# Gate and up low-rank products as three fp32r passes, later down weights, gate turns between base products

## The diff under test

The low-rank products of gate and up are written as three fp32r passes, like the base products. The low-rank activations (`low`) and each block's low-rank weights (`b_f`) are split into a high part (ScalarE, in the place of `w_d`) and a low part (VectorE, in the place of the source). Block f+1's weights are split at the head of the work on block f, on both engines. The down weights `w_d` are loaded once gate and up are done. In the last layer the transposes of the gates stand between base products. New semaphores are left out of the diff.

```diff
@@ -315,6 +315,15 @@
         wd_lo = sb(splits, "wd_lo", [P, 2, HID], F32R)
         act_hi = sb(splits, "act_hi", [P, 3, NTOK], F32R)
         splits.close()
+        ranks = ExitStack()
+        sb(ranks, "gap9", [P, TILES * HID + 2 * GROUPS * F + 2 * KT * P + 256 + KT * TOK + FT * TOK + GROUPS * FT * P])
+        low_hi = sb(ranks, "low_hi", [P, 2, TOK], F32R)
+        b_hi = sb(ranks, "b_hi", [P, 2, GROUPS, 2, P], F32R)
+        sb(ranks, "gap10", [P, FT * HID - 2 * TOK - 4 * GROUPS * P])
+        low_lo = sb(ranks, "low_lo", [P, 2, TOK], F32R)
+        sb(ranks, "gap11", [P, 2 * KT * P + GTOK + 2 * E3 + 648])
+        b_lo = sb(ranks, "b_lo", [P, 2, GROUPS, 2, P], F32R)
+        ranks.close()
         splits2 = ExitStack()
         sb(splits2, "gap7", [P, TILES * HID])
         w2_lo = sb(splits2, "w2_lo", [P, KT, HID], F32R)
@@ -633,8 +646,6 @@
             spread_f(0, 0, P)
             spread_f(1, 1, P)
 
-            sp.dma_start(w_d[:], t["w_d"]).then_inc(wd_in, 16)
-
             def load_a_d(h):
                 with sp.Fori(0, GROUPS // 2) as g:
                     for j, r in enumerate(adapters(g * SEQ_PER_GROUP + h * (B // 2), SEQ_PER_GROUP, 15)):
@@ -677,6 +688,8 @@
             next_f(9, 1, P)
             next_f(FT - 1, 0, FLAST)
             load_a2(1)
+            sp.wait_ge(gu_done, 4 * FT)
+            sp.dma_start(w_d[:], t["w_d"]).then_inc(wd_in, 16)
 
             for j in range(2):
                 sp.wait_ge(bf_in[j], 16 * ((FT + 1 - j) // 2))
@@ -874,12 +887,16 @@
                                 pe.wait_ge(x_lo_made, KT * n + k + 1)
                             nc.tensor.matmul(o, w_f_hi[w][:, k, 0:m], x_lo[:, k, cols], start=False, stop=False)
                         if n == 0 and w == 0:
-                            pe.wait_ge(bf_in[j], 16 * (pair + 1))
+                            pe.wait_ge(b_lo_made, f + 1)
                         if isinstance(pair, int) and f == 0:
-                            pe.wait_ge(low_made, 2 * n + w + 1)
+                            pe.wait_ge(low_lo_made, 2 * n + w + 1)
                         for g in range(2 * n, 2 * n + 2):
-                            last = nc.tensor.matmul(o[:, GTOK * (g % 2):GTOK * (g % 2) + GTOK], b_f[:, j, g, w, 0:m],
-                                                    low[:, w, GTOK * g:GTOK * (g + 1)], start=False, stop=(g == 2 * n + 1))
+                            part = o[:, GTOK * (g % 2):GTOK * (g % 2) + GTOK]
+                            toks = slice(GTOK * g, GTOK * (g + 1))
+                            nc.tensor.matmul(part, b_lo[:, j, g, w, 0:m], low_hi[:, w, toks], start=False, stop=False)
+                            nc.tensor.matmul(part, b_hi[:, j, g, w, 0:m], low_hi[:, w, toks], start=False, stop=False)
+                            last = nc.tensor.matmul(part, b_hi[:, j, g, w, 0:m], low_lo[:, w, toks], start=False,
+                                                    stop=(g == 2 * n + 1))
                         last.then_inc(gu_done, 1)
 
             gate_up(0, 0, P)
@@ -992,23 +1009,23 @@
                 nc.tensor.matmul(bank[:, tile % 4, :], hgT[:, tile, :], b3, start=False, stop=True).then_inc(lin3_done, 1)
 
 
-            for tile in range(4):
-                last_layer(tile)
-            for h in range(2):
+            def turn_gates(h):
                 pe.wait_ge(hg_made, 4 * (h + 1))
+                if h == 1:
+                    pe.wait_ge(hgt_made, 1)
                 for tile in range(4 * h, 4 * h + 4):
-                    if tile == 7:
-                        pe.wait_ge(hg_made, TILES)
                     last = nc.tensor.transpose(bank[:, 7, P * (tile % 4):P * (tile % 4) + P], hg[:, tile, :], ident[:])
                 last.then_inc(hg_turned, 1)
-                if h == 0:
-                    for tile in range(4):
-                        last_adapters(tile)
-                    last_layer(4)
-                    pe.wait_ge(hgt_made, 1)
+
+            for tile in range(3):
+                last_layer(tile)
+            turn_gates(0)
+            last_layer(3)
+            for tile in range(4):
+                last_adapters(tile)
+            turn_gates(1)
             for tile in range(4, TILES):
-                if tile > 4:
-                    last_layer(tile)
+                last_layer(tile)
                 last_adapters(tile)
 
 
@@ -1212,7 +1229,15 @@
                 nc.scalar.copy(w_f_hi[w][:].rearrange("p k m -> p (k m)"),
                                w_f[j][:, w].rearrange("p k m -> p (k m)")).then_inc(wf_hi_made, 1)
 
-            def silu(f, j, m, more=True):
+            def split_b(f, j, m=P):
+
+                act.wait_ge(bf_in[j], 16 * ((f - j) // 2 + 1) if isinstance(f, int) else 8 * (f - j) + 16)
+                nc.scalar.copy(b_hi[:, j, :, :, 0:m].rearrange("p g w m -> p (g w) m"),
+                               b_f[:, j, :, :, 0:m].rearrange("p g w m -> p (g w) m")).then_inc(b_hi_made, 1)
+
+            def silu(f, j, m, more=True, m_next=P):
+                if more:
+                    split_b(f + 1, 1 - j, m_next)
                 for n in range(2):
 
                     act.wait_ge(gu_done, 4 * f + 2 * n + 1)
@@ -1226,11 +1251,20 @@
 
             split_f(0, 0, 0)
             split_f(0, 0, 1)
+            for n in range(2):
+                for w in range(2):
+                    cols = slice(NTOK * n, NTOK * (n + 1))
+                    act.wait_ge(low_made, 2 * n + w + 1)
+                    nc.scalar.copy(low_hi[:, w, cols], low[:, w, cols]).then_inc(low_hi_made, 1)
+                if n == 0:
+                    split_b(0, 0)
             silu(0, 0, P)
             silu(1, 1, P)
-            with act.Fori(1, FT // 2) as i:
+            with act.Fori(1, FT // 2 - 1) as i:
                 silu(2 * i, 0, P)
                 silu(2 * i + 1, 1, P)
+            silu(FT - 3, 0, P)
+            silu(FT - 2, 1, P, m_next=FLAST)
             silu(FT - 1, 0, FLAST, more=False)
 
 
@@ -1549,6 +1583,14 @@
                                         ALU.subtract).then_inc(wf_lo_made, 1)
 
 
+            def split_b(f, j, m=P):
+
+                dve.wait_ge(b_hi_made, f + 1)
+                nc.vector.tensor_tensor(b_lo[:, j, :, :, 0:m].rearrange("p g w m -> p (g w) m"),
+                                        b_f[:, j, :, :, 0:m].rearrange("p g w m -> p (g w) m"),
+                                        b_hi[:, j, :, :, 0:m].rearrange("p g w m -> p (g w) m").bitcast(F32),
+                                        ALU.subtract).then_inc(b_lo_made, 1)
+
             split_f(0, 0, 0)
             for n in range(2):
                 dve.wait_ge(low_done, 2 * (n + 1))
@@ -1559,8 +1601,17 @@
                 for w in range(2):
                     keep_own(2 * n + w + 1, bank[:, 2 * w + n, :], low[:, w, NTOK * n:NTOK * (n + 1)], 0.5,
                              low_done, low_made)
-
-            def gate_times_up(f, j, m, more=True):
+                if n == 0:
+                    split_b(0, 0)
+                for w in range(2):
+                    cols = slice(NTOK * n, NTOK * (n + 1))
+                    dve.wait_ge(low_hi_made, 2 * n + w + 1)
+                    nc.vector.tensor_tensor(low_lo[:, w, cols], low[:, w, cols], low_hi[:, w, cols].bitcast(F32),
+                                            ALU.subtract).then_inc(low_lo_made, 1)
+
+            def gate_times_up(f, j, m, more=True, m_next=P):
+                if more:
+                    split_b(f + 1, 1 - j, m_next)
                 for n in range(2):
                     dve.wait_ge(gu_done, 4 * f + 2 * n + 2)
                     dve.wait_ge(silu_done, 2 * f + n + 1)
@@ -1571,9 +1622,11 @@
 
             gate_times_up(0, 0, P)
             gate_times_up(1, 1, P)
-            with dve.Fori(1, FT // 2) as i:
+            with dve.Fori(1, FT // 2 - 1) as i:
                 gate_times_up(2 * i, 0, P)
                 gate_times_up(2 * i + 1, 1, P)
+            gate_times_up(FT - 3, 0, P)
+            gate_times_up(FT - 2, 1, P, m_next=FLAST)
             gate_times_up(FT - 1, 0, FLAST, more=False)
 
             def split_part(j):
```

More of the change, by code:

```diff
@@ L444, in build @@
         low_made = sem("low_made")
+        low_hi_made = sem("low_hi_made")
+        low_lo_made = sem("low_lo_made")
+        b_hi_made = sem("b_hi_made")
+        b_lo_made = sem("b_lo_made")
         gu_done = sem("gu_done")
```

## The program it belongs to

```python
# layer 2: A, B of rank 16, one adapter per sequence
def lora_add(base, inp, A, B):
    t = jnp.einsum('bri,bni->bnr', A[0][ids], inp)
    return base + jnp.einsum('bor,bnr->bno', B[0][ids], t) * 0.5
gate = lora_add(x @ W_gate.T, x, A_gate, B_gate)      # 512 -> 1376
up   = lora_add(x @ W_up.T,   x, A_up,   B_up)
act  = silu(gate) * up
x    = x + lora_add(act @ W_down.T, act, A_down, B_down)
...
# layer 4: 8 experts of rank 16, the two best per token
h = jnp.einsum('btd,erd->bter', x, A)
x = x + (x @ W.T + 2.0 * jnp.einsum('bter,bte,eor->bto', h, gates, B))
```

## Baseline

| what | value |
|---|---|
| median of 3 runs | 1453.35 us (1452.24 to 1453.85) |
| the profiled execution | 1454.52 us, span 1452.6 us |
| TensorE busy | 1434.5 us, 99% of the span |
| VectorE, ScalarE busy | 1029.8 us (71%), 915.7 us (63%) |
| granted TensorE clock | 0.998 of full speed |
| copy of low-rank weights (`spread_f`), issue to landing | 5.5 us, 512 KB each |
| the down weights' load, issue to landing | 12.5 us, issued at 1118.76 |
| low-rank down products (L900) | 17.9 + 2.4 us of TensorE |
| ScalarE cast, VectorE subtraction, SiLU, of 128x512 | 0.62, 0.69, 0.60 us |

### Its profile

The page is one execution under the profiler, slowest core; times in us unless marked ns, Lnnn a source line. Parts: engine busy times, 40 slices in busy tenths (PEclk is TensorE's granted clock), DMA queues, the critical chain, the costliest instruction groups (busy, mean ns, idle before and its releaser), DMA issues.

```text
span 1452.6 us, 29355 instructions
## 1 busy us (share of the span) xinstructions
PE 1434.5 (99%) x8574; PEld 1237.6 (85%) x8574; DVE 1029.8 (71%) x2275; ACT 915.7 (63%) x2132; POOL 566.9 (39%) x567
## 2 busy tenths in 40 slices
PE   8999999999999999999999999999999999999998
PEld 6788888877899999999998998999998888888886
DVE  6788898859988888888899888888883221114743
ACT  5677777758977777777788777777773111113420
POOL 1677777744444444444444444444430000000000
PEclk9999999999999999999999999999999999999999
DMA  7334344578777777777899989777757534230001
GB/s 258 106 109 144 111 120 146 155 253 283 199 205 209 208 208 206 208 208 207 214 302 257 228 225 228 213 208 207 208 154 164 164 96 116 68 103 1 1 0 58
DMA packets 269722, 245.37 MB, mean 169 GB/s; under 512 B 38082, under 2 KB 237010, under 8 KB 266130
## 3 DMA queue, kind: packets, MB, share of 16 engines
q1 hardware_dynamic: 236946, 145.81, 36.1%
q0 software_dynamic: 30912, 88.45, 21.5%
q10 hardware_dynamic: 1728, 9.44, 1.7%
HBM read 210.59 MB, written 27.26 MB: 164 GB/s over the span
## 4 chain that ended last, share of the span: by engine, by line
PE 74%; issue 12%; POOL 7%; DMA 3%; DVE 2%; ACT 1%; ACTq 0%; POOLq 0%; DVEq 0%
PE o_ps L783 14%; PE pt_ps L763 7%; POOL rs L1743 5%; PE sc L752 4%; PE sc L754 4%; PE out_ps L800 4%; PE sc L753 4%; PE out_ps L802 4%; PE out_ps L801 4%; PE o_ps L789 4%; PE bank L871 3%; PE bank L875 3%; PE bank L867 3%; PE bank L881 3%; DMA q<-q_d 2%
## 5 line engine op out<-in xcount | busy, mean ns | idle before, releaser
L1757 POOL DMA_INDIRECT vc<-in_vcache,vrow x256 | 271.6, 1061 | 78.2 <-issue 78.2
L783 PEld LDWEIGHTS o_ps<-pT,vc 128*128 128x128 f32 x2048 | 266.5, 191 | 27.1 <-ACT pT L1097 6.8
L783 PE MATMUL o_ps<-pT,vc 128*128 128x128 f32 x2048 | 271.6, 275 | 3.2 <-ACT pT L1097 2.1
L1346 DVE CUSTOM_DVE_ANT_0 probs<-sc,mask 128x544 f32<-128x544 f32 x256 | 184.7, 721 | 93.0 <-PE sc L754 93.0
L1069 ACT ACTIVATE probs<-probs,rows 128x544 f32<-128x544 f32 x256 | 192.4, 751 | 46.2 <-DVE rows L1346 46.2
L1097 ACT COPY pT<-pt_ps 128x512 f32<-128x512 f32 x256 | 150.0, 586 | 103.1 <-PE pt_ps L763 102.2
L1368 DVE TENSOR_TENSOR kl<-kc,k_hi 128x544 fp32r<-128x544 f32 x256 | 184.5, 721 | 3.3 <-ACT k_hi L1082 3.3
L1755 POOL DMA_DIRECT2D vown<-v_d x64 | 47.6, 744 | 332.8 <-PE o_ps L789 332.8
L752 PE MATMUL sc<-k_hi,q_lo 128*128 128x256 f32 (+1 forms) x512 | 168.5, 329 | 4.1 <-DVE rows L1346 1.7
L1082 ACT CAST k_hi<-kc 128x544 fp32r<-128x544 f32 x256 | 162.8, 636 | 0.0
L718 PE MATMUL mm<-w_hi,xt_lo 128*128 128x512 f32 x384 | 159.1, 414 | 1.9 <-ACT w_hi L1027 1.9
(11 more groups left out here) (182 smaller groups left out, 2929.1 us busy)
## 6 DMA issues: line engine op xcount, KB each, us to landing
kc<-in_kcache SPq DMA_DIRECT2D x1024, 64.0 KB
q_d<-stage SPq DMA_DIRECT2D x64, 256.0 KB, 2.4
q<-q_d POOLq DMA_DIRECT2D x64, 256.0 KB, 4.8
w_raw<-in_wqkv SPq DMA_DIRECT2D x11, 1024.0 KB, 5.8
wo_raw<-in_wo ACTq DMA_DIRECT2D x8, 1024.0 KB, 8.7
w_f<-in_w_gu SPq DMA_DIRECT2D x11, 512.0 KB, 4.1
b_gu<-in_b_gu SPq DMA_DIRECT2D x32, 172.0 KB, 5.9
a_gu_raw<-b_gu SPq DMA_DIRECT2D x10, 512.0 KB, 5.5
```

What stands on the lines that cost most here:

```text
L783: last = nc.tensor.matmul(o_ps[:, u % 2, g * P:(g + 1) * P], vc[u % 2][:, c, D * g:D * g + D], pT[:, n % 2, c * P:(c + 1) * P], start=(g = ...
L1346: nc.vector.tensor_tensor_reduce(out=probs[:, n % 2, 0:KEYS], in0=sc[:, SC0:SC0 + KEYS], in1=mask[:], scale=-SCALE, scalar=BIG, op0=ALU.ad ...
L1757: nc.gpsimd.indirect_dma_start(out=vc[u % 2][:, i, :], out_offset=None, in_=t["vcache"], in_offset=bass.IndirectOffsetOnAxis(ap=vrow[:, u, ...
```

## Forecast, written ahead of the run

TensorE was taken to bound the kernel where the change acts. From 1453.35 us, minus 6.6 (gate and up), minus 1.4 (last layer), plus 4.2 (block 6 stall) gave 1449.6 us, range 1446.0 to 1453.0.

## Measured

New time over old: 0.9982, so close to no change.

| | before | after |
|---|---|---|
| median of 20 runs, us | 1453.26 (1450.79 to 1457.58) | 1451.13 (1447.41 to 1452.95) |
| profiled execution, span | 1454.52, 1452.6 | 1452.95, 1451.1 |
| gate and up stage in the trace (first base product to first down low-rank product) | 161.14 us | 159.84 us |
| from there to the last layer's first product | 130.66 us | 130.66 us |
| last layer, to the start of its last two adapter products | 31.23 us | 29.33 us |

The ratio of the times is 0.9982, interval 0.9974 to 0.9990: faster by 0.18%. The two touched stages fall by 1.30 and 1.90 us, 3.2 together; what lies between them takes the same time. In the profiled execution of after, gate and up also begin 1.80 us later, at 1127.09 instead of 1125.29, behind TensorE instructions that the change does not touch.

A forecast was written before the change was run, and what follows sets the result against it.

The forecast's parts named there:

- A unit falls from 3.66 to 3.51 us, 44 units save 6.6: Gate and up: per bank, six fp32r products (0.72 us) replace two fp32 products (0.87), saving 6.6 us over 44 banks.
- The 0.87 us for the old pair: Gate and up: time of the two plain fp32 low-rank products per bank, 3.66 us less 2.79 for twelve fp32r products.
- The copy for block 6 is issued late, ScalarE holds the weight split behind it, 4.2 us lost: Gate and up, block 6: copy queued behind 32 small loads lands about 1211, TensorE starts near 1213.3, not 1209.8; 4.2 lost.
- a second stumble: Gate and up, block 6: after starting near 1213.3 TensorE stumbles once more, 0.7 us, within the 4.2 lost.
- The two waits for the turned gates, 1.4 us, get covered: Last layer: base products cover TensorE's two waits for the turned gates, saving 1.4 us.
- Nothing is lost at the down weights: Down stage: weights land some 13 us after gate and up, low-rank down products hide 19, so no loss.
- The rival in which the copy and the down weights come several us later, 1454.4: Block 6 and down stage: late copy and late down weights make 9 us of waits, ending at 1454.4; no separate chance.

## Afterwards

### Why the prediction was right, and where its sizes were off

The main cause of the outcome: the three fp32r passes take 6.75 us off gate and up, and a stall of 5.45 us at block 6, which the change itself makes, gives most of that back. Both are shown: with the 32 small loads that stand ahead of block 6's copy in the sync engine's queue issued in two halves, 16 before that copy and 16 behind it, TensorE waits nowhere in the stage, which takes 154.39 us instead of 161.14 before and 159.84 with the change as it stands, and the time falls from 1451.13 to 1445.03 us (from 0.9982 to 0.9944 of the kernel before).

- The time was forecast at 1449.6 us, range 1446.0 to 1453.0, and came to 1451.13. A gain over 0.2% was given the best chance, 0.60; the measured one is 0.18%, interval 0.10% to 0.26%, just under that line, so the outcome is the one that had 0.33.
- "A unit falls from 3.66 to 3.51 us, 44 units save 6.6": right. 6.75 were saved where nothing stalled. The price was taken from score products of the same shape in attention, 0.12 us from start to start, and the new products run at just that. The 0.87 us for the old pair was a difference, and holds as one: from the start of the fp32 products to the next base product 0.68 us pass, and the first four base products behind them take 1.12 instead of 0.93.
- "The copy for block 6 is issued late, ScalarE holds the weight split behind it, 4.2 us lost": right in place and mechanism, 1.25 us too small. The forecast start of block 6, 1213.3, is 88.0 us after the start of the stage, and it was 88.00 with the change. The forecast put 3.5 us on the wait and 0.7 on a second stumble; they took 3.64 and 0.53, the second for VectorE's low part of the weights. With the split of the low-rank weights moved behind that of the gate weights, and the loads as late as ever, the stage took 155.61 us: 4.23 us of the loss went with ScalarE's order alone, as all of it went with the loads in two halves. The loss needs both, so these shares are not to be added.
- What the 4.2 lacks is a term for the clock: it priced the products after the wait at their usual pace. After 3.64 us without a product the granted clock fell to 0.50, and the eight products in that stretch took 1.26 us more than elsewhere; without that the loss is 4.19. With 15 dead products (their result is overwritten) in the gap the clock stayed at 1.00, the same eight products were 1.16 us faster, and the stage took 158.30 us; the rest of those 1.54 us came from a slightly earlier start of the block and a shorter wait for VectorE.
- "The two waits for the turned gates, 1.4 us, get covered": right in kind, too small: the last layer is 1.90 us shorter. The waits view counts only the idle time after the modelled end of the transposes (0.68 twice). From the transposes' start to the next product it was 1.27 us, and is 0.35 with some 0.09 at the product behind, 1.66 for the two. The other 0.24 stays open, and no run tried this part of the change by itself.
- "Nothing is lost at the down weights": right. They land 9.3 us after their issue, and TensorE runs through. The same 130.66 us pass before and after the change from the end of gate and up to the last layer. The rival in which the copy and the down weights come several us later, 1454.4, did not arise: the copy landed 5.4 us after its issue, about as before.
- The stages of the trace sum to 6.75 - 5.45 + 1.90 = 3.2 us, where 6.6 - 4.2 + 1.4 = 3.8 was forecast: what was too small on the two savings hid half of what was too small on the stall, and that is luck. The medians differ by 2.13, and the interval of the ratio, 1.5 to 3.8 us, holds 3.2. The rest is not settled; the front of the kernel scatters more than that.

The Trainium skill says that ScalarE's and VectorE's queues are strictly first in, first out (PSUM — Partial Sum Buffer, section "Engine vs sequencer instructions"). By that rule the split of the gate weights cannot pass the split that waits for the copy; the trace agrees: ScalarE idles for 14.76 us, until 1212.99, with a SiLU behind it whose input TensorE had made by about 1201, when it began the next unit.

The Trainium skill also describes products that run at the low clock after a wait for data (TensorE: Matmul & The Clock Gate, section "HAM oscillation — how this bites in real kernels"). The trace agrees: four products of 512 columns took 1.88 us after the wait, at a granted clock of 0.50, and 0.93 otherwise.

### What to carry to other kernels

When an instruction that waits for a transfer is put at the head of an engine's work and that engine runs its instructions in order, look for the one iteration in which that transfer is late, and price everything behind it on that engine; put it as late as its user allows. A saving on the busiest engine also moves its deadlines earlier, while a queue full of small loads does not get faster (the same 32 loads held the sync engine's queue 21.07 us before the change and 21.24 after). And where a trace shows the clock falling after such an idle stretch of TensorE, price the products behind it at the lower clock.

### What was not expected of the hardware

- An idle stretch of 3.64 us in a stage that ran at full clock cost 1.26 us more behind it, at a granted clock of 0.50 (1.16 by the run with dead products in the gap); an idle stretch of 0.6 us (the kernel with the split moved, whose waits view shows 0.4 of it) left the clock at 1.00.
- In the four kernels with the change, which are the same up to there, everything ahead of gate and up took from 1121.70 to 1127.15 us in four profiled executions: a scatter of 5.45 us, by chance as large as the stall. Yet the first five blocks of gate and up, also the same in all four, took 70.32, 70.32, 70.32 and 70.33 us. So the length of a stage in the trace settles differences of a microsecond here, which single times do not.
